# Transformer block with a mixture of experts: the stretch between attention and the expert tiles reordered, and an entry table laid out by slot

## The chip, the cores and the metric

The kernel runs on one core of a Trainium2 chip. The metric is the device time of one execution in microseconds (us), as the median of several runs. One core has five engines with a queue each, in order: TensorE (PE, matmuls and transposes; PEld is its weight load), VectorE (DVE), ScalarE (ACT), GpSimd (POOL), and SyncE (SP), which here only issues transfers. They wait for each other on semaphores.

## The reference, cut to what matters

```python
x = L0_attn_x                                             # (4, 256, 256)
h = layernorm(x) * (1 + ca) + sa
x = x + ga * attention(h)                                 # 16 heads of 16, ends in @ Wo + bo
h = layernorm(x) * (1 + cb) + sb
gate_logits = einsum('bsd,de->bse', h, gate_kernel)       # 8 experts
w, idx = top_k(gate_logits, 2); w = softmax(w)
h0, h1 = einsum('bsd,edm->bsem', h, w0), einsum('bsd,edm->bsem', h, w1)   # 256 -> 512
out = einsum('bse,bsem,emd->bsd', combine, silu(h0) * h1, wo)             # 512 -> 256
x = x + gb * out
```

The modulation vectors come from `silu(c) @ wmod`. All is float32; each row goes through its two chosen experts only in the kernel, since the other weights are zero.

## The kernel before

Four batches of 256 rows are handled as two blocks of 128 each. Attention runs batch by batch; the output projection and the routing of batch b - 1 are spread over the attention steps of batch b. For the last batch (b = 3) they come after attention, between the first expert tiles.

Every float32 product that needs accuracy is made of three matmuls (`three`, line 1195): each operand is split into a high part (ScalarE copies it to fp32r) and a low part (VectorE subtracts).

**Output projection of a batch.** `o_rows(b, qt)` transposes the attention output into PSUM, `divide` applies the denominators, `o_columns` transposes back, `split_o` (ScalarE, then VectorE) makes high and low, `project_o` multiplies, `residual` adds. All of it uses one PSUM bank, `ps_w`, and `take_w` makes TensorE wait until the last reader of that bank is done. `variance`, GpSimd's `rsqrt` and `normalise2` follow, then `h2_columns`, `keep_h2T` and `logits`.

**Routing.** `choose` takes the two best experts of each row; `exp_gap` (ScalarE) and `weigh` make the weights; `ranks` and `place` give each (row, expert) pair a slot in its expert's region of 1024 slots. `route` (GpSimd) scatters a 16-byte entry (row number, weight) per pair to the table `info_d` in DRAM with four indirect transfers per batch. The table stands by the position in the tile first and the block second, so `place` (lines 942 to 955) turns a slot into (slot % 128) * 65 + slot / 128. The padding entries are written once from `pad_info`.

**Tiles.** A tile is 128 slots of one expert. `counts`, `keep_count`, `plan`, `plan_rows` and `keep_plan` work out which expert and which block each tile has, once for the first NA = 5 tiles after three batches are routed (`plan_ok` 1) and once for the other 18 (`plan_ok` 2). Per tile j: SP loads the entries (`for_gather`, `tile_rows`, line 439), GpSimd gathers the rows (`gather`), TensorE transposes them (`columns_x`), ScalarE and VectorE split them (`keep_x`, `split_x`) and the expert's weights (`split_e`), `hidden` makes two halves of 512 columns, `silu` and `gate_up` join them, `columns_i` transposes, `keep_i` (VectorE, line 1097) copies to SBUF, `down` multiplies, `scale_y` weighs, `add_rows` adds to the sums in DRAM by an indirect transfer.

**Order.** It is written out by hand for each engine: VectorE lines 1127 to 1177, TensorE 1487 to 1521, ScalarE 767 to 788, GpSimd 596 to 614, SP 459 to 474. Each queue runs in that order. On GpSimd `gather(0)` to `gather(3)`, `rsqrt`, `keep_h2`, `route(3)`, `add_rows(0)` and `gather(4)` share one queue. On SP the second half of the output weights `wex` is loaded once the last residual is done (`load_wex(1)`).

## Time and profile before

| | us |
|---|---|
| median of 3 runs | 326.6 (323.76 to 328.17) |
| profiled execution, its own time | 324.06 |
| its span, first to last instruction | 322.3 |
| TensorE busy | 251.0 (78%) |
| VectorE busy | 221.5 (69%) |
| ScalarE busy | 135.2 (42%) |
| GpSimd busy | 130.9 (41%) |
| mean granted TensorE clock | 0.841 |

Shares are means over stages with different limits: attention runs to about 157 us, the expert tiles follow at a steady rate from about 210 us. Times in the rows are from the start of the span. A chain of waits is followed back from the last instruction, at each step to what released it. A granted clock of 1.00 is 2.4 GHz, 0.50 is 1.2 GHz.

### The profile page before, as it was taken

To read this page: it belongs to the slowest core of one execution; us is meant where nothing else is said; L and a number is where in the kernel's file an instruction comes from. 1 tells how busy PE (TensorE), PEld (TensorE's weight loads), DVE (VectorE), ACT (ScalarE), POOL (GpSimd) and SP (SyncE) were. 2 spreads that over 40 slices of the span, in tenths; PEclk is the share of its full clock that TensorE was granted. 3 is DMA by queue.
4 is the path that set the end of the run, shared out by engine and by line. 5 is a ranking of instruction groups with operands and counts; after the bars stand their busy time and mean duration, and the time that the engine had idled before them with its cause. 6 is when DMAs were issued, how large, how long until landed. Compare 5 with 4: busy or idle time off the path is not lost.

```text
span 322.3 us, 5021 instructions
## 1 busy us (share of the span) xinstructions
PE 251.0 (78%) x1528; PEld 193.3 (60%) x1528; DVE 221.5 (69%) x489; ACT 135.2 (42%) x189; POOL 130.9 (41%) x135
## 2 busy tenths in 40 slices
PE   6683694894886897767543979699999999999940
PEld 5562573553764464544322758488888888888830
DVE  2875578663678577655554789688888888888620
ACT  5661122533264234436323573336464655647100
POOL 5295130047301040141143316656556575665430
PEclk9997567567897559779857798799999999999995
DMA  6845534475681081046442920434353434434225
GB/s 218 271 116 137 141 97 120 151 293 172 170 290 65 4 295 35 33 116 249 152 145 66 306 89 1 66 83 71 80 93 58 97 61 92 69 82 80 40 31 146
DMA packets 33690, 39.32 MB, mean 122 GB/s; under 512 B 10928, under 2 KB 25856, under 8 KB 33600
## 3 DMA queue, kind: packets, MB, share of 16 engines
q1 hardware_dynamic: 26400, 25.19, 25.2%
q0 software_dynamic: 7200, 13.29, 19.0%
q10 hardware_dynamic: 64, 0.52, 0.4%
q8 instruction: 13, 0.21, 0.3%
q14 instruction: 13, 0.11, 0.1%
HBM read 25.80 MB, written 7.78 MB: 104 GB/s over the span
## 4 chain that ended last, share of the span: by engine, by line
PE 52%; DVE 17%; DMA 10%; issue 8%; POOL 6%; ACT 2%; SPq 1%; POOLq 1%; ACTq 0%; DVEq 0%
PE ps_t L1195 20%; PE ps_s L1482 11%; DMA xg<-h_rows,etg 5%; PE ps_s L1245 4%; PE ps_pv L1283 4%; DVE mx L862 3%; PE ps_pv L1473 3%; PE ps_t L1270 2%; POOL routed L561 2%; PE ps_s L1447 2%; PE ps_w L1195 2%; DMA w_raw<-L_attn_Wq 2%; PE ps_w L1292 1%; DVE stats L808 1%; DMA mixture_sums<-ys,ets 1%
## 5 line engine op out<-in xcount | busy, mean ns | idle before, releaser
L591 POOL DMA_INDIRECT mixture_sums<-ys,ets x23 | 47.5, 2064 | 42.1 <-DVE ys L1112 21.5
L1124 DVE TENSOR_TENSOR elo<-w,ehi 128x1024 fp32r<-128x1024 f32 x46 | 55.8, 1220 | 7.0 <-issue 6.0
L862 DVE TENSOR_REDUCE mx<-ps_s 128x2 f32<-128x512 f32 x64 | 41.1, 683 | 14.1 <-PE ps_s L1245 14.0
L753 ACT ACTIVATE ehi<-w 128x1024 fp32r x46 | 46.0, 1050 | 0.8 <-issue 0.8
L661 ACT ACTIVATE probs<-ps_t 128x1024 f32<-128x1024 f32 x32 | 31.8, 1025 | 33.9 <-PE ps_t L1270 33.9
L1482 PE MATMUL ps_s<-wex,iT 128*128 x184 | 45.2, 390 | 0.9 <-DVE iT L1100 0.9
L1195 PE MATMUL ps_t<-ehi,xhi 128*128 128x512 f32 x92 | 39.5, 429 | 0.0
L760 ACT ACTIVATE act<-ps_t 128x512 f32<-128x512 f32 x23 | 13.7, 597 | 56.7 <-PE ps_t L1195 56.7
L1482 PEld LDWEIGHTS ps_s<-wex,iT 128*128 128x128 f32 x184 | 34.3, 196 | 5.1 <-issue 1.1
L1195 PE MATMUL ps_t<-ehi,xlo 128*128 128x512 f32 x92 | 37.3, 405 | 0.0
L1195 PE MATMUL ps_t<-elo,xhi 128*128 128x512 f32 x92 | 37.0, 402 | 0.0
L1245 PE MATMUL ps_s<-ks,qs 64*128 64x256 f32 x128 | 24.8, 388 | 11.8 <-DVE mx L862 9.2
L561 POOL DMA_INDIRECT routed<-info,slot x16 | 16.1, 1008 | 36.1 <-DVE slot L954 32.5
L578 POOL DMA_INDIRECT xg<-h_rows,etg x23 | 24.7, 1075 | 14.0 <-DMA etg<-routed 7.7
L1245 PEld LDWEIGHTS ps_s<-ks,qs 64*128 64x128 f32 x128 | 17.2, 251 | 17.5 <-DVE mx L862 13.5
L1283 PE MATMUL ps_pv<-probs,va 128*32 128x256 f32 x256 | 21.5, 465 | 1.5 <-ACT probs L661 1.3
L505 POOL TENSOR_TENSOR rstd<-veps,mhalf 128x2 f32<-128x2 f32 x8 | 5.7, 718 | 39.8 <-DVE veps L810 39.8
L1195 PEld LDWEIGHTS ps_t<-ehi,xlo 128*128 128x128 f32 x92 | 18.0, 195 | 4.3
L1095 DVE TENSOR_TENSOR inter<-ps_t,act 128x512 f32<-128x512 f32 x23 | 15.9, 691 | 6.6 <-ACT act L760 4.5
L1270 PE MATMUL ps_t<-qs,ks 64*128 64x256 f32 x128 | 18.5, 389 | 2.3 <-ACT probs L661 1.2
L1195 PEld LDWEIGHTS ps_t<-elo,xhi 128*128 128x128 f32 x92 | 18.2, 198 | 3.3
L1195 PEld LDWEIGHTS ps_t<-ehi,xhi 128*128 128x128 f32 x92 | 18.3, 199 | 3.1
(171 smaller groups left out, 440.6 us busy)
## 6 DMA issues: line engine op xcount, KB each, us to landing
w<-L_ffn_w_kernel SPq DMA_DIRECT2D x16, 512.0 KB, 6.0
wex<-L_ffn_wo_kernel SPq DMA_DIRECT2D x8, 512.0 KB, 5.7
gates<-mod_scratch SPq DMA_DIRECT2D x4, 512.0 KB, 5.2
wmod_sb<-L_wmod SPq DMA_DIRECT2D x3, 512.0 KB, 4.8
qs<-qk SPq DMA_DIRECT2D x12, 128.0 KB, 2.5
ks<-qk SPq DMA_DIRECT2D x12, 128.0 KB, 4.1
qs<-qk POOLq DMA_DIRECT2D x12, 128.0 KB, 2.9
ks<-qk POOLq DMA_DIRECT2D x12, 128.0 KB, 3.7
```

The costliest lines, as they stand in the source:

```text
L561: nc.gpsimd.indirect_dma_start(out=info_d, out_offset=bass.IndirectOffsetOnAxis(ap=slot[:, t, c:c + 1], axis=0), in_=info[:, t, c, :], in_ ...
L578: nc.gpsimd.indirect_dma_start(out=xg[j % 4][:], out_offset=None, in_=h2_d[0:(B - 1) * L] if j < NA else h2_d, in_offset=bass.IndirectOffs ...
L591: nc.gpsimd.indirect_dma_start(out=acc_d, out_offset=bass.IndirectOffsetOnAxis(ap=ets[par][:, TOK:TOK + 1], axis=0), in_=ys[par][:], in_of ...
L661: nc.scalar.activation(probs[:, g % 4], ps_t[g % 2][:], ACT.Exp, scale=1.0 / DH).then_inc(exp_ok, 1)
L753: nc.scalar.activation(ehi[par][:, k, :], w01[:, bass.ds(e, 1), k, :], ACT.Copy).then_inc(ehi_ok, 1)
L862: nc.vector.reduce_max(mx[:, b % 2, qt, NG * hp + 2 * gg:NG * hp + 2 * gg + 2], ps_s[hp][:], AX.X).then_inc(mx_ok, 1)
L1124: nc.vector.tensor_tensor(elo[par][:, k, :], w01[:, bass.ds(e, 1), k, :].rearrange("p e f -> p (e f)"), ehi[par][:, k, :].bitcast(F32), AL ...
L1195: ins = nc.tensor.matmul(out, s, m, start=first and i == 0, stop=last and i == 2)
L1245: last = nc.tensor.matmul(ps_s[hp][:, i, :], qs[b % 3][r:r + HR, g, P * qt:P * qt + P], ks[b % 3][r:r + HR, g, :], start=True, stop=True)
L1270: last = nc.tensor.matmul(ps_t[g % 2][:, hp, L * kc:L * kc + L], ks[b % 3][r:r + HR, g, P * kc:P * kc + P], qs[b % 3][r:r + HR, g, :], sta ...
L1283: last = nc.tensor.matmul(ps_pv[r:r + 32, n % 2, :], va[:, b % 3, kc, h, :], probs[:, h // 2 % 4, h % 2, L * kc:L * kc + L], start=kc == 0 ...
L1482: last = nc.tensor.matmul(ps_y, iT[par][:, m, :], wex[:, bass.ds(e, 1), m, :], start=m == 0, stop=m == FC - 1)
```

## The change

- **Entry table by slot.** `info_d` is laid out in slot order. `place` ends in one cast instead of a cast, a shift, a mask and a combination. `tile_rows` reads 128 entries that lie together; the plan stores the first row (block times 128) instead of the block. `pad_info` has 65 partitions with 128 entries instead of 128 with 65, and shares SBUF with `h2r`, so `normalise2(0)` waits for its transfer.
- **Last batch's projection in own banks.** `o_rows` goes to the two halves of `ps_t[0]`, `o_columns` and `project_o` to the halves of `ps_t[1]`; `take_w` is not called for them. `project_o` and `hidden` can be issued in halves. `rden` has a column set for each half.
- **Order.** Both `o_rows` and `divide` come first, then `counts` and the plan, cut in two (`tile_experts`, `tile_blocks`) around `split_o`. Residual, variance, `normalise2`, `h2_columns`, `logits`, `choose`, `ranks`, `weigh` and `place` of the last batch move up, around tile 0 and 1. ScalarE does `split_o` before it waits for the plan, `keep_h2T` and `exp_gap` before `silu(0)`. GpSimd's `rsqrt` moves ahead of `gather(1)`. The second plan moves up by about one tile.
- **`keep_i` moves from VectorE to ScalarE**, at the end of each loop pass, for all tiles.

```diff
@@ -120,11 +120,11 @@
...
         olo = at("olo", [P, KC, L], F32R, late + 24576)
-        rden = sb("rden", [P, HEADS], F32)
-
+        rden = sb("rden", [P, QT, HEADS], F32)
+
+        pad_info = at("pad_info", [NB, P, ENT], I32, top[0])
         h2r = sb("h2r", [P, QT, D], F32)
         info = sb("info", [P, QT, 2, ENT], I32)
-        pad_info = sb("pad_info", [P, NB, ENT], I32)
         h2T = sb("h2T", [P, KC, L], F32)
@@ -144,9 +144,6 @@
...
         slotf = sb("slotf", [P, QT, 2], F32)
-        slot_n = sb("slot_n", [P, QT, 2], U32)
-        slot_b = sb("slot_b", [P, QT, 2], U32)
-        slot_p = sb("slot_p", [P, QT, 2], U32)
         slot = sb("slot", [P, QT, 2], U32)
@@ -186,6 +183,18 @@
...
         ps_plan = [ps_s[0][:, 0, :], ps_w]
+        ps_or = [ps_t[0][:, qt, :] for qt in range(QT)]
+        ps_oc = ps_t[1][:, 0, :].rearrange("p (k t) -> p k t", k=KC)
+        ps_po = ps_t[1][:, 1, :].rearrange("p (t n) -> p t n", t=QT)
+
+        def o_place(b, qt):
+            return ps_or[qt] if b == B - 1 else ps_w[:]
+
+        def oc_place(b):
+            return ps_oc if b == B - 1 else ps_wk
+
+        def po_place(b):
+            return ps_po if b == B - 1 else ps_wk
@@ -403,7 +412,7 @@
...
             sp.dma_start(h2_d[B * L:B * L + P], h2T[:].rearrange("p k t -> p (k t)")).then_inc(pad_out, 16)
-            sp.dma_start(info_d.rearrange("(p r) c -> p r c", p=P), pad_info[:]).then_inc(pad_out, 16)
+            sp.dma_start(info_d.rearrange("(r p) c -> r p c", p=P), pad_info[:]).then_inc(pad_out, 16)
@@ -438,8 +447,8 @@
-                blk = sp.value_load(tblock_i[0:1, j:j + 1], min_val=0, max_val=NB - 1)
-                return info_d.rearrange("(p r) c -> p r c", p=P)[:, bass.ds(blk, 1), :]
+                first = sp.value_load(tblock_i[0:1, j:j + 1], min_val=0, max_val=P * (NB - 1))
+                return info_d[bass.ds(first, P), :]
@@ -448,13 +457,13 @@
...
                     sp.wait_ge(xg_in[j % 2], 16 * (j // 2))
-                sp.dma_start(etg[j % 2][:].unsqueeze(1), tile_rows(j)).then_inc(etg_in[j % 2], 16)
+                sp.dma_start(etg[j % 2][:], tile_rows(j)).then_inc(etg_in[j % 2], 16)
...
                     sp.wait_ge(y_added[j % 2], 16 * (j // 2))
-                sp.dma_start(ets[j % 2][:].unsqueeze(1), tile_rows(j)).then_inc(ets_in[j % 2], 16)
+                sp.dma_start(ets[j % 2][:], tile_rows(j)).then_inc(ets_in[j % 2], 16)
@@ -527,7 +536,7 @@
...
             link(nc.gpsimd.memset(pad_info[:], 0))
-            nc.gpsimd.iota(pad_info[:, :, TOK], [[0, NB]], base=B * L, channel_multiplier=1).then_inc(pad_ok, 1)
+            nc.gpsimd.iota(pad_info[:, :, TOK], [[1, P]], base=B * L, channel_multiplier=0).then_inc(pad_ok, 1)
             nc.gpsimd.memset(h2T[:], 0.0).then_inc(pad_ok, 1)
@@ -597,8 +606,8 @@
...
             gather(0)
+            rsqrt(1, B - 1)
             gather(1)
-            rsqrt(1, B - 1)
             gather(2)
@@ -671,7 +680,7 @@
...
                     act.wait_ge(wo_ps, b)
-                nc.scalar.activation(ohi[:], ps_wk, ACT.Copy).then_inc(ohi_ok, 1)
+                nc.scalar.activation(ohi[:], oc_place(b), ACT.Copy).then_inc(ohi_ok, 1)
@@ -759,26 +768,35 @@
+            def keep_i(j):
+
+                act.wait_ge(i_ps, j + 1)
+                if j >= 2:
+                    act.wait_ge(y_ps, j - 1)
+                nc.scalar.activation(iT[j % 2][:].rearrange("p m t -> p (m t)"), ps_i, ACT.Copy).then_inc(iT_ok, 1)
+
             def split_ahead(j):
+            split_o(B - 1)
             act.wait_ge(plan_ok, 1)
...
             e = [expert(0), expert(1), expert(2)]
-            split_o(B - 1)
             split_e(0, e[0])
...
             keep_x(0)
+            keep_h2T(B - 1)
+            exp_gap(B - 1)
+            silu(0)
             keep_x(1)
-            silu(0)
             split_e(2, e[2])
             silu(1)
-            keep_h2T(B - 1)
+            keep_i(0)
             keep_x(2)
             split_ahead(0)
-            exp_gap(B - 1)
+            keep_i(1)
             for j in range(1, NT):
@@ -786,6 +804,8 @@
...
                     split_ahead(j)
+                if j + 1 < NT:
+                    keep_i(j + 1)
@@ -870,23 +890,23 @@
-                o = ps_w[:].rearrange("p (h c) -> p h c", h=HEADS)
+                o = o_place(b, qt).rearrange("p (h c) -> p h c", h=HEADS)
                 dve.wait_ge(tr1_ps, QT * b + qt + 1)
-                link(nc.vector.reciprocal(rden[:], o[:, :, DH]))
+                link(nc.vector.reciprocal(rden[:, qt, :], o[:, :, DH]))
                 nc.vector.tensor_tensor(on[:, qt, :].rearrange("p (h d) -> p h d", h=HEADS), o[:, :, 0:DH],
-                                        rden[:].unsqueeze(2).broadcast_to([P, HEADS, DH]),
+                                        rden[:, qt, :].unsqueeze(2).broadcast_to([P, HEADS, DH]),
                                         ALU.mult).then_inc(on_ok, 1)
...
                 dve.wait_ge(ohi_ok, b + 1)
-                nc.vector.tensor_tensor(olo[:], ps_wk, ohi[:].bitcast(F32), ALU.subtract).then_inc(olo_ok, 1)
+                nc.vector.tensor_tensor(olo[:], oc_place(b), ohi[:].bitcast(F32), ALU.subtract).then_inc(olo_ok, 1)
...
                 ga = gates[:, GA, b, :].unsqueeze(1).broadcast_to([P, QT, D])
-                link(nc.vector.tensor_tensor(on[:], ps_wk, ga, ALU.mult))
+                link(nc.vector.tensor_tensor(on[:], po_place(b), ga, ALU.mult))
                 s = xs[:, QT * b:QT * b + QT, :]
@@ -897,6 +917,8 @@
...
                     dve.wait_ge(h2T_ps, b)
+                else:
+                    dve.wait_ge(pad_out, 48)
                 for t in range(QT):
@@ -947,12 +969,7 @@
...
                 link(nc.vector.tensor_reduce(slotf[:], hot[:], AX.X, ALU.add))
-
-                link(nc.vector.tensor_copy(slot_n[:], slotf[:]))
-                link(nc.vector.tensor_scalar(slot_b[:], slot_n[:], 7, None, ALU.logical_shift_right))
-                link(nc.vector.tensor_scalar(slot_p[:], slot_n[:], P - 1, None, ALU.bitwise_and))
-                nc.vector.scalar_tensor_tensor(out=slot[:], in0=slot_p[:], scalar=float(NB), in1=slot_b[:],
-                                               op0=ALU.mult, op1=ALU.add).then_inc(slot_ok, 1)
+                nc.vector.tensor_copy(slot[:], slotf[:]).then_inc(slot_ok, 1)
@@ -962,7 +979,7 @@
-            def plan(n):
+            def tile_experts(n):
@@ -972,6 +989,8 @@
...
                 link(nc.vector.tensor_reduce(texp[:], pick[:], AX.X, ALU.add))
+
+            def tile_blocks(n):
@@ -981,7 +1000,7 @@
...
                                                     op0=ALU.mult, op1=ALU.add))
-                nc.vector.tensor_scalar(tblock[:], tblock[:], NB - 1.0, None, ALU.min)
+                nc.vector.tensor_scalar(tblock[:], tblock[:], NB - 1.0, float(P), ALU.min, ALU.mult)
                 nc.vector.tensor_scalar(texp[:], texp[:], NE - 1.0, None, ALU.min).then_inc(plan_col, 1)
@@ -1094,11 +1113,6 @@
-            def keep_i(j):
-                par = j % 2
-                dve.wait_ge(i_ps, j + 1)
-                nc.vector.tensor_copy(iT[par][:].rearrange("p m t -> p (m t)"), ps_i).then_inc(iT_ok, 1)
-
             def split_x(j):
@@ -1124,42 +1138,42 @@
+            divide(B - 1, 0)
+            divide(B - 1, 1)
             keep_count(0, 0.0)
-            plan(0)
-            divide(B - 1, 0)
+            tile_experts(0)
+            split_o(B - 1)
+            tile_blocks(0)
             keep_plan(0)
-            dve.wait_ge(plan_ok, 1)
-            divide(B - 1, 1)
-            split_o(B - 1)
-            keep_taken()
-            split_e(0, expert(0))
             residual(B - 1)
-            split_x(0)
             dve.wait_ge(x2_ok, B)
             variance(1, B - 1)
+            keep_taken()
+            dve.wait_ge(plan_ok, 1)
+            split_e(0, expert(0))
+            normalise2(B - 1)
+            split_x(0)
             split_e(1, expert(1))
+            e = [expert(2), expert(3)]
+            choose(B - 1)
             split_x(1)
-            e = [expert(2), expert(3)]
-            normalise2(B - 1)
             gate_up(0)
-            gate_up(1)
-            keep_i(0)
-            split_x(2)
-            split_e(2, e[0], [0])
-            choose(B - 1)
-            split_e(2, e[0], range(1, KC))
             weigh(B - 1)
             place(B - 1)
+            split_e(2, e[0], [0])
+            gate_up(1)
+            split_e(2, e[0], range(1, KC))
+            split_x(2)
+            keep_count(1, P - 1.0)
             scale_y(0)
-            keep_i(1)
-            split_e(3, e[1])
-            keep_count(1, P - 1.0)
+            tile_experts(1)
+            tile_blocks(1)
+            split_e(3, e[1], [0])
+            keep_plan(1)
+            split_x(3)
             gate_up(2)
-            split_x(3)
-            plan(1)
+            split_e(3, e[1], range(1, KC))
             scale_y(1)
-            keep_i(2)
-            keep_plan(1)
             split_e(4, expert(4))
@@ -1169,15 +1183,7 @@
...
                 if j + 3 < NT:
-                    e = expert(j + 3)
-                    split_e(j + 3, e, [0])
-                if j + 1 < NT:
-                    keep_i(j + 1)
-                if j + 3 < NT:
-                    split_e(j + 3, e, range(1, KC))
-
-
-
+                    split_e(j + 3, expert(j + 3))
@@ -1287,32 +1293,39 @@
...
                 pe.wait_ge(oT_ok, 2 * (b + 1))
-                take_w()
+                if b < B - 1:
+                    take_w()
+                    w_reader[0] = (on_ok, QT * b + qt + 1)
+                o = o_place(b, qt)
                 for n in range(HEADS // 4):
-                    last = nc.tensor.transpose(ps_w[:, P * n:P * n + P], oT[:, n, P * qt:P * qt + P], ident[:])
+                    last = nc.tensor.transpose(o[:, P * n:P * n + P], oT[:, n, P * qt:P * qt + P], ident[:])
                 last.then_inc(tr1_ps, 1)
-                w_reader[0] = (on_ok, QT * b + qt + 1)
...
                 pe.wait_ge(on_ok, QT * (b + 1))
-                take_w()
+                if b < B - 1:
+                    take_w()
+                    w_reader[0] = (olo_ok, b + 1)
+                o = oc_place(b)
                 for k in range(KC):
                     for qt in range(QT):
-                        last = nc.tensor.transpose(ps_wk[:, k, P * qt:P * qt + P], on[:, qt, P * k:P * k + P], ident[:])
+                        last = nc.tensor.transpose(o[:, k, P * qt:P * qt + P], on[:, qt, P * k:P * k + P], ident[:])
                 last.then_inc(tr2_ps, 1)
-                w_reader[0] = (olo_ok, b + 1)
-
-            def project_o(b):
+
+            def project_o(b, halves=range(QT)):
                 pe.wait_ge(olo_ok, b + 1)
-                take_w()
+                if b < B - 1:
+                    take_w()
+                    w_reader[0] = (x2_ok, b + 1)
                 pe.wait_ge(wsplit_ok, 4)
-                for qt in range(QT):
+                o = po_place(b)
+                for qt in halves:
                     for k in range(KC):
                         c = slice(P * qt, P * qt + P)
-                        last = three(ps_wk[:, qt, :], (ohi[:, k, c], olo[:, k, c]),
+                        last = three(o[:, qt, :], (ohi[:, k, c], olo[:, k, c]),
                                      (whi[:, 3, k, :], wlo[:, 3, k, :]), k == 0, k == KC - 1)
-                last.then_inc(wo_ps, 1)
-                w_reader[0] = (x2_ok, b + 1)
+                if QT - 1 in halves:
+                    last.then_inc(wo_ps, 1)
@@ -1450,19 +1463,21 @@
-            def hidden(j):
+            def hidden(j, halves=(0, 1)):
                 par = j % 2
-                pe.wait_ge(xlo_ok, j + 1)
-                if j >= 2:
-                    pe.wait_ge(inter_ok, j - 1)
-                pe.wait_ge(elo_ok, KC * j + KC)
-                for n in range(2):
+                if 0 in halves:
+                    pe.wait_ge(xlo_ok, j + 1)
+                    if j >= 2:
+                        pe.wait_ge(inter_ok, j - 1)
+                    pe.wait_ge(elo_ok, KC * j + KC)
+                for n in halves:
                     for k in range(KC):
...
                                      (ehi[par][:, k, f], elo[par][:, k, f]), k == 0, k == KC - 1)
-                last.then_inc(hid_ps, 1)
+                if 1 in halves:
+                    last.then_inc(hid_ps, 1)
@@ -1484,27 +1499,29 @@
+            o_rows(B - 1, 0)
+            o_rows(B - 1, 1)
             counts(B - 1)
-            o_rows(B - 1, 0)
+            o_columns(B - 1)
+            project_o(B - 1, [0])
             plan_rows(0)
-            o_rows(B - 1, 1)
-            o_columns(B - 1)
-            project_o(B - 1)
+            project_o(B - 1, [1])
             pe.wait_ge(plan_ok, 1)
-            pe.wait_ge(oT_ok, 2 * B)
-            pe.wait_ge(exp_ok, NG * B)
             columns_x(0)
             e = expert(0)
+            h2_columns(B - 1)
+            hidden(0, [0])
+            logits(B - 1)
+            hidden(0, [1])
             columns_x(1)
-            hidden(0)
+            ranks(B - 1)
+            pe.wait_ge(x2_ok, B)
             hidden(1)
-            h2_columns(B - 1)
             columns_i(0)
+            counts(B)
             columns_x(2)
-            logits(B - 1)
             pe.wait_ge(wex_in, 16 * NE)
             down(0, e)
-            ranks(B - 1)
             for j in range(1, NT):
@@ -1513,8 +1530,6 @@
...
                 if j == 1:
-                    counts(B)
-                if j == 2:
                     plan_rows(1)
```

## Rows read from the trace of the kernel before

**Rows 1.** Chain of waits by time, the end: start us, length us, what

```profile
209.68 0.44 PE ps_pv L1473 x4
...
297.60 2.77 PE ps_t L1195 x12
300.37 0.22 PE ps_s L1447 x2
300.59 1.73 PE ps_s L1482 x8
302.32 0.44 PE ps_pv L1473 x4
```

**Rows 2.** Same view, the way into tile 0

```profile
164.60 3.32 DMA routed<-info,slot
...
171.38 4.29 DMA xg<-h_rows,etg
...
175.80 0.68 PE ps_s L1447 x2
```

**Rows 3.** Same view, the last batch's routing up to tile 4

```profile
189.35 0.10 DVE lg L914
...
191.11 0.08 DVE picked L926
...
194.50 0.04 DVE slot L954
...
202.43 3.36 DMA xg<-h_rows,etg
...
205.83 0.62 PE ps_s L1447 x2
206.46 3.22 PE ps_s L1482 x8
```

**Rows 4.** Timeline of TensorE: start, length, what, [idle time before, releaser]

```profile
191.34 0.31 PE L1359 MATMUL ps_w<-picked,ones_bf 128*128 128x8 bf16 x6 [1.38 <-DVE picked L926]
```

**Rows 5.** Windows: sum, busy PE, PEld, DVE, ACT, POOL, clock, DMA share, GB/s

```profile
175.80:182.00 6.20, 5.17 (x14) 3.94 (x15) 4.35 (x10) 2.05 (x3) 2.43 (x2) 0.50 0.77 245
...
192.00:193.00 1.00, 0.66 (x3) 0.69 (x4) 0.93 (x5) 0.84 (x1) 0.00 (x0) 0.65 0.05 16
```

**Rows 6.** Chain of waits, after the first and around the second place

```profile
112.69 0.61 DVE mx L862
...
139.85 0.18 DVE slot_b L952
...
140.43 0.18 DVE rden L875
```

**Rows 7.** Same view, GpSimd at the start

```profile
21.81 0.43 POOL h2T L531
```

**Rows 8.** Timeline of VectorE, end of the residual and one steady tile

```profile
173.05 0.69 DVE L891 TENSOR_TENSOR xs<-on,xs 128x512 f32<-128x512 f32 x1
...
213.53 0.69 DVE L1095 TENSOR_TENSOR inter<-ps_t,act 128x512 f32<-128x512 f32 x1
214.14 0.41 DVE L1105 TENSOR_TENSOR xlo<-ps_s,xhi 128x256 fp32r<-128x256 f32 x1
```

**Rows 9.** Timeline of ScalarE, second routing and one steady tile

```profile
190.04 1.28 ACT L687 ACT_TABLE_LOAD   x1
191.34 0.20 ACT L687 ACTIVATE edlt<-dlt 128x2 f32<-128x2 f32 x1
...
213.40 0.38 ACT L742 ACTIVATE xhi<-ps_s 128x256 fp32r<-128x256 f32 x1
213.77 2.01 ACT L753 ACTIVATE ehi<-w 128x1024 fp32r x2
218.06 0.60 ACT L760 ACTIVATE act<-ps_t 128x512 f32<-128x512 f32 x1 [2.28 <-PE ps_t L1195]
```

**Rows 10.** Timeline of GpSimd, the gather ahead of the last scatters

```profile
186.69 1.01 POOL L578 DMA_INDIRECT xg<-h_rows,etg  x1 [1.85 <-DMA etg<-routed]
```

## Prediction

> **What bounds the kernel now.** I read the page's slices first (VectorE and TensorE trade the lead until slice 20, after which TensorE is at 9 tenths), then the chain of waits in order of time, then the timeline of each engine from 155 to 225 us, and last the windows for the granted clock. From 209.68 us on the chain is TensorE alone: from `columns_i(3)` to `columns_i(21)` are 18 expert tiles, (302.32 - 209.68) / 18 = 5.15 us each, and the pieces of one tile (2.77 for `hidden`, 0.22, 1.73, 0.44) add up to 5.16: TensorE never waits there [rows 1]. So the end moves only if this train starts sooner (its first `columns_i` at 209.68) or if its period grows.
>
> Ahead of it the bound is no engine but a string of hand-offs: the slots of batch 2 and the scatter of its entries, the load of a tile's entries, the gather of its rows, and TensorE starting on tile 0 at 175.80 [rows 2]. Then comes the same string for the last batch: logits chosen from 189.35 on, slots at 194.66, four scatters and one `add_rows` on GpSimd, and only then `gather(4)`, whose rows land 3.36 us after 202.43, where TensorE has stood idle for 2.9 us [rows 3]. I keep two marks: A = tile 0's rows are there (175.80) and C = 209.68.
>
> Between A and C TensorE loses time in two ways. Idle: 1.38 us for `picked` [rows 4], 2.9 for tile 4's rows, and 1.0 + 0.5 + 0.5 in three short waits of the same timeline, 6.3 us. Half clock: the granted clock is 0.50 (1.2 GHz) for the 6.2 us after A, after 4.3 us in which TensorE had nothing to do; it falls again within 192 to 193, after the idle 1.38 and a short burst [rows 4, 5]; and after the idle 2.9, where eight matmuls of `down(2)` take 3.22 instead of 1.73 [rows 1, 3]. These cost about 3.0 + 1.7 + 1.7 = 6.4 us against the full clock (half of each slow stretch of 6.1, 3.4 and 3.4 us). 12.7 us in all are there to be won.
>
> **Part 1: slots without conversion.** The entry table in slot order needs one cast where four operations stood. Three leave, from 139.85 to 140.43, 0.58 us [rows 6]. `place` runs three times before A. After `place(0)` the next maximum (112.69) and after `place(1)` the next `divide` (140.43) follow in the chain without a gap, and `place(2)` itself sends the scatter: 3 x 0.58 = 1.7 us off A. After `place(3)` the same 0.6 comes off the slots of the last batch. In the plan one multiply is folded into the clamp, so that step costs nothing. The last batch's wait is not on A.
>
> The table's padding is now written from 65 partitions with 512 words, where 128 partitions had 260. GpSimd's fill and `iota` stand in the chain at 21 us, just ahead of the fill of `h2T`, also 512 words, 0.43 us [rows 7]. No row has the new shape: it costs between 0 and 0.43 us more for the fill; the `iota` stays below the same. I take 0.25 for both, since a fill of 260 words can't be free. The new wait of `normalise2(0)` for `pad_out` comes at about 100 us, and that transfer is issued before 60: nothing, and if it were late, VectorE's whole queue would stand behind it. Net: A comes 1.45 to 1.7 us earlier; I take 1.6, 174.2.
>
> Entries are now neighbours in memory. The loads have the same 128 pieces of 16 bytes, so I leave them alone; for the scatters see the rivals.
>
> **Part 2: the output projection in its own banks.** `o_rows` writes two banks, so both go at once, no longer each behind a `divide`; `counts` moves behind them and the plan is cut in two around `split_o`; ScalarE does `split_o` before it waits for the plan. Walking the queues with the durations of before, the residual ends near 168 instead of 173.7 [rows 8], and `plan_ok` comes near 165.7 (it came near 164.1; the `o_rows` and divides now ahead of it cost 2.5 us, the earlier start gives 1 back), 0.6 us before the scatter lands, 164.60 + 3.32 - 1.6 = 166.3 [rows 2]: A is still set by the scatter. If the plan came 1 us later than this, A would slip by 0.4, not more than about 2 with my worst reading. GpSimd now does `rsqrt` before `gather(1)`, which delays tile 1 by 0.9 us; it is not wanted before 181.
>
> What the earlier residual buys: variance, `normalise2` and the logits of the last batch no longer lie behind tiles 0 and 1. From A = 174.2: `columns_x(0)` and `h2_columns` to 175.5, split and `keep_h2T` to 176.1, half of `hidden(0)` at half clock 2.77 (2 x 2.77 / 2 [rows 1]) less overlap to 178.7, logits 1.0 to 179.7, `choose` 189.35 to 191.19 = 1.84 to 181.5. Then `hidden(0)`'s second half ends at 181.5 too.
>
> **Part 3: the price.** ScalarE now runs `exp_gap(3)` before `silu(0)`. That needs `dlt`, 181.0; 0.2 for the exponential; then the table load for Silu, 1.28, to 182.5; `silu(0)` 0.60, `keep_x(1)` 0.38 [rows 9], VectorE's `split_x(1)` 0.41 [rows 8]: `hidden(1)` starts at 183.9, where TensorE is free from 182.3. That is a new idle of 1.6 us, longer than the 1.38 after which the clock fell before [rows 4]. I therefore count a second slow stretch, 1.7 us. Before, the loads of a table lay where no matmul waited for them, so this cost is new.
>
> One rule speaks against this change. In the trace the load of 190.04 took 1.28 us and the exponential behind it began 0.02 us after it [rows 9]. The Trainium skill (ScalarE: Activation LUTs, What ACT_TABLE_LOAD costs) puts a switch at about 2.66 us, load and drain; by it the new wait would be 1.4 us longer, and the forecast 1.4 us higher. The trace does not show the drain, so I leave it out of the sum.
>
> VectorE goes on with `gate_up(0)` 0.69 [rows 8], `weigh` and `place`, about 1.7 without the three operations: slots at 186.3 instead of 194.66. GpSimd must first issue `gather(3)`, whose entries landed behind the second half of `wex` at 186.69 [rows 10]; that load starts 1.7 us earlier with A, so 185 to 186.1. Scatters from 186.5, then `add_rows(0)`, then `gather(4)`: its rows landed 205.79 - 194.66 = 11.1 us after the slots [rows 3], so 197.6. TensorE wants them at 200 to 202: the 2.9 us idle go, and the slow stretch after it.
>
> TensorE from 183.9: `hidden(1)` and `hidden(2)` with `columns_i(0)`, `down(0)`, `columns_i(1)` between; `plan_rows(1)` waits 0.5 for VectorE, and `hidden(3)` 0.7 for the split weights, plus some 0.5 around `keep_i(0)` on ScalarE.
>
> **The sum.** A: -1.6. Idle after A: 6.3 before; after, 0.6 (h2's split) + 1.6 + 0.5 + 0.5 + 0.7 = 3.9: -2.4. Half clock: 6.4 before; after, about 5.2 us slow at the start, 2.6, and 1.7 at 184: 4.3, -2.1. The extra projection work is the same on both sides. Sum -6.1; I round to -5.7, since a half-known order loses a few tenths at each hand-over. The profiled execution took 324.06 us; 1.8 of that lies outside its span of 322.3, and so it becomes 318.4; the median of the runs shown is 326.6, 0.8% above it, giving 320.9, called 321.0 (1.7% less).
>
> **Part 4: `keep_i` on ScalarE.** Per tile ScalarE has 0.60 + 0.38 + 2.01 = 3.0 us and idles 2.28 before `silu` [rows 9]; VectorE's copy becomes 0.6 us there, 3.6 of 5.15. It sits last in its loop, behind the split: `silu` starts 3.3 us after `columns_i(j)`, so `keep_i(j+1)` is done at 7.2, and `down(j+1)` wants it at 5.15 + 0.44 + 2.77 + 0.22 = 8.6. Hidden, with 1.4 us to spare. VectorE's copy leaves and is worth nothing, since TensorE is the bound.
>
> **Rivals.**
> (a) The forecast: 321.0, alone 319.5 to 323.
> (b) The clock holds through the 1.6 us at 184, and the tenths aren't lost: -1.7 and some tenths more, 318.8 to 319.5. For: single gaps of that size earlier at full clock. Against: [rows 4, 5].
> (c) Gain half eaten: the plan, now behind both divides, is later than the scatter (+1 to 2 at A), or the new chain over the table load is 1.4 longer. 323 to 325. For: margins of 0.6 us and of nothing, on paths with ten hand-overs each. Against: both begin earlier than I need.
> (d) Slower: `keep_i` on ScalarE enters the period. It decides from 1.4 us of delay per tile; then each 0.1 more costs 18 x 0.1 = 1.8 us, so 0.5 more cost 9 and give 330. For: it stands behind 2 us of split. Against: 1.5 us of idle are left per tile.
> (e) Neighbouring 16-byte entries written by several scatters get in each other's way. A bears it in full, the last batch has 2 to 4 us cover. Scatter landing is 3.32 us now [rows 2]; twice that is +3.3, 324.5. It would have to be +6 for no gain.
> (f) The change brings more: both clock falls at the start shrink because TensorE has project and transposes at 158 to 167 and no idle before hidden(1): -9, 317.
>
> **Chances.** (a) 0.42, (b) 0.22, (c) 0.14, (d) 0.04, (e) 0.06, (f) 0.12. About 2% can be told from no change here. Faster by over 2% is below 320.1: (b), (f) and a fifth of (a): 0.42. Slower: (d) and a tail of (e): 0.06. Within 2%: 0.52. The range leaves out (d) and the ends: 316.5 to 325.
>
> **What would show it.** `slot` three operations shorter, A at 174 to 174.5; slots of batch 3 at 186 to 187; `columns_x(4)` without idle; the clock at 0.5 after 184 for (a), 1.0 for (b); period still 5.15 and ScalarE's idle before `silu` at about 1.6, or (d). The forecast fails if `hidden(1)` waits well over 1.6, if A doesn't move, or if the period grows.

## The result, and the profile after

The ratio of the changed kernel to the one before is 0.985, with a 95% interval of 0.982 to 0.989: 1.5% faster, or 321.8 us against the 326.6 shown (forecast: 321.0). It compares the quick executions of each kernel, those within 1.5% of its fastest, which are 6 of 20 for the changed kernel and 17 of 20 for the one before. Over all twenty, the changed kernel ran from 318.1 to 331.0 us and the one before from 323.0 to 329.4, and the medians are 324.95 and 325.09 us. So the ratio says 1.5% faster, and the median of all says no gain. The changed kernel spreads wider, and the experiments come back to that.

| | before | after |
|---|---|---|
| profiled execution, own time, us | 324.06 | 323.18 |
| its span | 322.3 | 321.4 |
| TensorE busy | 251.0 | 248.6 (77%) |
| VectorE busy | 221.5 | 206.3 (64%) |
| ScalarE busy | 135.2 | 144.5 (45%) |
| GpSimd busy | 130.9 | 130.1 (40%) |
| mean granted clock | 0.841 | 0.836 |

The two profiled executions lie only 0.9 us apart, less than the ratio says and more than the medians do; they tell where the time went. The chain of waits after (start us, length us, what), from the last scatter of batch 2 on:

```profile
159.53 1.02 POOL routed L570
...
163.39 6.08 DMA routed<-info,slot
...
173.07 3.61 DMA xg<-h_rows,etg
...
176.82 0.66 PE ps_s L1460 x2
...
186.91 3.02 PE ps_t L1201 x12
...
202.87 3.81 DMA mixture_sums<-ys,ets
...
207.45 4.23 DMA mixture_sums<-ys,ets
...
212.45 5.70 DMA mixture_sums<-ys,ets
...
229.05 3.82 DMA mixture_sums<-ys,ets
...
236.09 5.15 DMA xg<-h_rows,etg
...
241.28 0.44 PE ps_s L1460 x2
```

Two things differ from [rows 1, 2]. The last scatter of batch 2 starts earlier (163.39 against 164.60) but takes 6.08 us to land where it took 3.32, so A comes at 176.82, 1.0 us later than before instead of 1.6 earlier. And from 202.87 to 236 the chain is no longer TensorE: it is a string of adds to `mixture_sums`, each waiting for the landing of the one before. From 241.28 on it is TensorE again.

Timeline of TensorE after (start, length, engine, line, what, [idle before, releaser]):

```profile
184.70 0.30 PE L1372 MATMUL ps_w<-picked,ones_bf 128*128 128x8 bf16 x6 [0.41 <-DVE picked L948]
...
186.91 0.47 PE L1201 MATMUL ps_t<-ehi,xhi 128*128 128x512 f32 x1 [1.68 <-issue]
...
203.71 0.44 PE L1460 MATMUL ps_s<-ident,xg 128*128 128x128 f32 x2 [0.81 <-DMA xg<-h_rows,etg]
```

The wait for `picked` is 0.41 instead of 1.38 [rows 4], the wait for tile 4's rows 0.81 instead of 2.92, and the new idle time ahead of `hidden(1)` is 1.68. ScalarE shows what it is made of:

```profile
183.97 0.20 ACT L696 ACTIVATE edlt<-dlt 128x2 f32<-128x2 f32 x1 [4.44 <-DVE dlt L942]
184.19 1.28 ACT L769 ACT_TABLE_LOAD   x1
185.49 0.60 ACT L769 ACTIVATE act<-ps_t 128x512 f32<-128x512 f32 x1
185.98 0.38 ACT L751 ACTIVATE xhi<-ps_s 128x256 fp32r<-128x256 f32 x1
...
219.47 0.60 ACT L769 ACTIVATE act<-ps_t 128x512 f32<-128x512 f32 x1 [1.80 <-PE ps_t L1201]
```

GpSimd shows the last batch's routing: its `gather(3)` waits 7.47 us for entries that were issued behind the second half of `wex`, and so is done 2.1 us after the slots (188.93):

```profile
189.02 2.04 POOL L587 DMA_INDIRECT xg<-h_rows,etg  x1 [7.47 <-DMA etg<-routed]
191.36 1.92 POOL L570 DMA_INDIRECT routed<-info,slot  x1 [0.30 <-issue]
```

The windows (us; busy PE, PEld, DVE, ACT, POOL; granted clock; DMA share; GB/s) show that the clock held through the idle 1.68:

```profile
184.00:186.00 2.00, 0.82 (x18) 0.49 (x16) 0.54 (x4) 1.97 (x4) 0.00 (x0) 1.00 1.03 359
186.00:188.00 2.00, 1.08 (x5) 0.94 (x6) 1.51 (x7) 2.00 (x4) 0.00 (x0) 1.00 0.94 334
```

`columns_i(3)`, mark C, comes at 205.78 instead of 209.52, 3.7 us earlier. But from `columns_i(3)` to `columns_i(22)` it now takes 99.10 us instead of 97.56 (304.88 - 205.78, 307.08 - 209.52): 1.5 of the 3.7 us are given back in the steady part. What GpSimd waits for in the window 205 to 315, first before, then after (engine, line, waited for: us in total, times, longest):

```profile
POOL mixture_sums L591 <- DVE ys L1112: 21.5, 12, 3.0
POOL mixture_sums L591 <- DMA mixture_sums<-ys,ets: 14.0, 8, 2.1
```

```profile
POOL mixture_sums L600 <- DMA mixture_sums<-ys,ets: 23.9, 13, 3.0
POOL mixture_sums L600 <- DVE ys L1126: 11.9, 6, 2.9
```

By this view, most adds before waited for their own rows (`ys`); after, most wait for the add before them. But the kernel before was already close to a tie. Two of its adds, one of each kind, in GpSimd's timeline:

```profile
236.69 2.19 POOL L591 DMA_INDIRECT mixture_sums<-ys,ets  x1 [1.62 <-DVE ys L1112]
247.05 2.14 POOL L591 DMA_INDIRECT mixture_sums<-ys,ets  x1 [1.71 <-DMA mixture_sums<-ys,ets]
```

Both started 0.77 us behind the landing of the add before them, as did 14 of the 22 that have one before them (four more within 0.86). From the third add to the twentieth, all but one also came 0.74 to 0.84 us behind their own rows. Which wait ended last was mostly decided by less than 0.1 us.

### The profile page after: what moved, and what is told of

The parts are those of the page before. It is cut to its first block, busy times and chain, and to the rows that moved or that the text cites. A ratio compares the mean times of both kernels' runs of the same rounds, so it can differ in the third digit from the quotient of the medians.

```text
span 321.4 us, 5025 instructions
## 1 busy us (share of the span) xinstructions
PE 248.6 (77%) x1528; PEld 191.5 (60%) x1528; DVE 206.3 (64%) x454; ACT 144.5 (45%) x210; POOL 130.1 (40%) x135
## 4 chain that ended last, share of the span: by engine, by line
PE 42%; DMA 19%; DVE 17%; issue 9%; POOL 6%; ACT 3%; SPq 1%; POOLq 1%; ACTq 0%; DVEq 0%
PE ps_t L1201 15%; DMA mixture_sums<-ys,ets 9%; PE ps_s L1497 7%; PE ps_pv L1289 4%; PE ps_s L1251 4%; DVE mx L882 4%; DMA routed<-info,slot 3%; DMA xg<-h_rows,etg 3%; PE ps_t L1276 2%; PE ps_w L1301 2%; PE ps_pv L1488 2%; PE ps_w L1201 2%; POOL routed L570 2%; DMA w_raw<-L_attn_Wq 1%; PE ps_w L1343 1%
## 5 line engine op out<-in xcount | busy, mean ns | idle before, releaser
L600 POOL DMA_INDIRECT mixture_sums<-ys,ets x23 | 45.3, 1971 | 45.0 <-DMA mixture_sums<-ys,ets 23.9
L1138 DVE TENSOR_TENSOR elo<-w,ehi 128x1024 fp32r<-128x1024 f32 x46 | 54.4, 1221 | 6.6 <-issue 4.9
L1497 PE MATMUL ps_s<-wex,iT 128*128 x184 | 43.8, 381 | 1.2 <-ACT iT L776 1.2
L1201 PE MATMUL ps_t<-ehi,xhi 128*128 128x512 f32 x92 | 38.7, 421 | 2.2 <-issue 1.7
L1497 PEld LDWEIGHTS ps_s<-wex,iT 128*128 128x128 f32 x184 | 33.2, 190 | 5.4 <-issue 1.7
L1201 PE MATMUL ps_t<-elo,xhi 128*128 128x512 f32 x92 | 36.3, 395 | 0.0
L1251 PEld LDWEIGHTS ps_s<-ks,qs 64*128 64x128 f32 x128 | 17.4, 252 | 17.3 <-DVE mx L882 12.8
L1201 PEld LDWEIGHTS ps_t<-ehi,xhi 128*128 128x128 f32 x92 | 17.6, 191 | 5.3 <-issue 2.5
```

The lines of the kernel that those rows point to most:

```text
L600: nc.gpsimd.indirect_dma_start(out=acc_d, out_offset=bass.IndirectOffsetOnAxis(ap=ets[par][:, TOK:TOK + 1], axis=0), in_=ys[par][:], in_of ...
L1138: nc.vector.tensor_tensor(elo[par][:, k, :], w01[:, bass.ds(e, 1), k, :].rearrange("p e f -> p (e f)"), ehi[par][:, k, :].bitcast(F32), AL ...
L1201: ins = nc.tensor.matmul(out, s, m, start=first and i == 0, stop=last and i == 2)
L1251: last = nc.tensor.matmul(ps_s[hp][:, i, :], qs[b % 3][r:r + HR, g, P * qt:P * qt + P], ks[b % 3][r:r + HR, g, :], start=True, stop=True)
L1497: last = nc.tensor.matmul(ps_y, iT[par][:, m, :], wex[:, bass.ds(e, 1), m, :], start=m == 0, stop=m == FC - 1)
```

## The experiments

Two questions stood open. Why did A come later: the entry table (neighbouring 16-byte entries, rival (e)), or only one execution's chance? And what gave back time after C: the chain of adds, `keep_i` on ScalarE, or chance? "Landing" is the view of one tile's instructions: least, median and most from issue to landing of the four scatters of a batch. C is `columns_i(3)`, "train" the time from it to `columns_i(22)`, a "link" the mean time from one add to the next, from the second to the last (before: 5.14 us; after: 5.16). Ratios are made as above; medians are of all executions. All diffs are against the changed kernel unless said; those of e10, e11 and e12 are against e9, e10 and e11. Profiles differ in when attention ends: the first scatter of batch 2, mark S, starts between 157.0 (e5) and 163.2 (e3). So A and C are also given as distances from S (before: A - S = 15.1, C - S = 48.8; after: 17.3 and 46.3).

**e1: the changed kernel again.**

> The changed kernel once more, for a second profile beside the other runs. All theories: scatters of the entry table land late again (medians of the four batches near 10, 7.5, 5.5 and 3.1 us, where before had 5.4, 5.5, 3.5 and 2.1), tile 0's rows near 176.8 us, the scalar load for Silu again between the last batch's exponential and hidden(1), which starts about 1.7 us late at full clock. Time 0.98 to 0.99 of before, with a wider spread than before's.

Ratio 0.988 (0.982 to 0.994), median 321.91 us, against 323.46 for the kernel before in the same session. Median landing of batches 0 to 3: 8.7, 9.0, 4.9, 3.2 us. C 205.43 (A - S = 16.3, C - S = 44.7), train 102.1; 19 of 22 adds were released by the landing of the add before, and a link took 5.42 us. The late scatters are not chance, and the train's loss was larger here than in the first profile.

**e2: the new order with the old table.** `place`, `tile_rows`, the plan's clamp and `pad_info` are as before:

```diff
-                nc.vector.tensor_copy(slot[:], slotf[:]).then_inc(slot_ok, 1)
+                link(nc.vector.tensor_copy(slot_n[:], slotf[:]))
...
-                return info_d[bass.ds(first, P), :]
+                return info_d.rearrange("(p r) c -> p r c", p=P)[:, bass.ds(blk, 1), :]
```

> The changed kernel with the entry table of before (position first, 1040 bytes between neighbouring slots, four operations at the end of place, padding from 128 partitions); order, banks and keep_i stay changed. Theory N (neighbouring 16-byte entries land late): medians of scatter landing return to about 5.4, 5.5, 3.5, 2.1 us, the last scatter of batch 2 lands near 168 instead of 169.5, tile 0's rows come near 175.3, TensorE's steady train starts about 1.5 us sooner than in the changed kernel; ratio to before 0.975 to 0.983. Rival C (they land late because they are issued earlier, into the transfer of the output weights): landing stays near 10, 7.5, 5.5, and with three operations more in place the kernel is 0.6 to 1.5 us slower than the changed one, ratio 0.987 to 0.992.

Ratio 0.985 (0.978 to 0.993), median 322.63, above the 0.975 to 0.983 that was expected. This trace has no landing times for the scatters. But SP's first load of entries, which waits for them among others, starts 3.4 us after the last scatter of batch 2 did (165.70 - 162.33), where it took 7.2 us in after (170.55 - 163.39) and 4.4 in before (168.99 - 164.60). A 171.77 (A - S = 13.3 instead of 17.3), C 202.98 (C - S = 44.5), but train 101.1, with 18 adds released by the landing of the add before and a link of 5.36. An A that lies 4 us nearer to S bought nothing that the ratio shows: half clock up to about 187 took a part of it before C, the train the rest.

**e3: the old order with the new table** (the kernel before with the part "entry table by slot" alone):

```diff
-                link(nc.vector.tensor_copy(slot_n[:], slotf[:]))
-                link(nc.vector.tensor_scalar(slot_b[:], slot_n[:], 7, None, ALU.logical_shift_right))
...
+                nc.vector.tensor_copy(slot[:], slotf[:]).then_inc(slot_ok, 1)
```

> The kernel before with only the entry table by slot (one cast, contiguous loads, padding from 65 partitions). Theory N: attention 1.1 us sooner, but scatters land 2 to 4 us later, so tile 0's rows come 1 to 1.5 us later than before and the kernel is at 1.000 to 1.006 of before. Rival C: scatters as before, three times 0.6 us gained, ratio 0.993 to 0.996.

Ratio 1.004 (1.001 to 1.007), median 324.62 against 323.46. Landing 7.4, 7.2, 4.9, 2.5 against 5.4, 5.5, 3.5, 2.1 before. A - S is 16.4, C - S 49.8. The three operations saved per `place` don't pay for slower scatters: the table alone is no gain, and what the changed kernel gains is the new order's.

**e4: 208 bytes between neighbouring slots.** Ranks are counted in steps of 13 entries, so that `place` needs two operations and slots of one tile lie 208 bytes apart (rows of padding spread to match):

```diff
-            link(nc.gpsimd.memset(upper[:], 1.0))
+            link(nc.gpsimd.memset(upper[:], 13.0))
...
-                return info_d[bass.ds(first, P), :]
+                return info_all[bass.ds(first, 13 * P), :].rearrange("(p r) c -> p r c", r=13)[:, 0:1, :]
```

> The changed kernel with a table in which neighbouring slots are 208 bytes apart (13 entries), so that no two share a piece of 64 bytes, but two or three share 512. Two operations at the end of place, two more in the plan, pad rows 640 instead of 128 with eight more fills early: only the landing of the scatters is read from it. If sharing a piece of 64 bytes is the cause, the landing medians are those of before (5.4, 5.5, 3.5, 2.1 us); if nearness within 512 bytes or the order of addresses is, they stay at or near 10, 7.5, 5.5, 3.1. Rival C: they also stay.

323.06 us, one execution; with five times the padding rows it is read for its landings alone. The landing of batch 0's scatters (least, median, most), in the order before, after, e4:

```profile
DMA to landing us min/median/max: 4.4/5.4/5.9
```

```profile
DMA to landing us min/median/max: 6.8/10.0/12.1
```

```profile
DMA to landing us min/median/max: 4.0/5.0/5.3
```

All batches of e4: 5.0, 5.9, 3.8, 2.2, near those of the old table (5.4, 5.5, 3.5, 2.1). The landing that ends batch 2, in the chain of waits, is 3.08 us, against 6.08, 4.83, 4.82, 5.15 and 4.62 in the five kernels with 16 bytes (after, e1, e3, e5, e7) and 3.32, 3.34, 3.76 and 2.76 in before, e6, e8 and e9. e4 keeps the new order and e3 the old one, and e4's `place` has two operations where the changed kernel has one. So it is the distance of 16 bytes that costs, not the order. Where between 16 and 208 bytes it ends was not tried.

**e5: a second table of sums.** Adds of odd tiles go to a table of their own, so an add waits only for the last but one. The output leaves the odd tiles out:

```diff
-                if j:
-                    pool.wait_ge(y_added[1 - par], 16 * ((j + 1) // 2))
+                if j >= 2:
+                    pool.wait_ge(y_added[par], 16 * (j // 2))
...
-                    out=acc_d, out_offset=bass.IndirectOffsetOnAxis(ap=ets[par][:, TOK:TOK + 1], axis=0),
+                    out=(acc_d, acc2_d)[par], out_offset=bass.IndirectOffsetOnAxis(ap=ets[par][:, TOK:TOK + 1], axis=0),
```

> The changed kernel, but the odd tiles add their rows into a second table of sums, which is not added to the output (the odd tiles' contributions are left out), so that an add waits only for the add two tiles back. Theory K (the chain of adds, one after the other, has become a bound: in the changed kernel's profile 14 of 22 adds waited for the landing of the one before, with 8 in before, and the train of tiles needs 99.1 us from columns_i(3) to columns_i(22) where before needs 97.6): TensorE's train runs at 5.15 us per tile again, 97.6 us, no waits for gathered rows in it; the time falls by 2 to 6 us to about 0.972 to 0.980 of before, and its spread shrinks. Rival P (the rest of the expected gain was lost in the stretch itself): the time stays at 0.985 to 0.99.

Median 318.92 us (316.2 to 321.3), against 324.31 for the kernel before in the same session; the profiled one took 316.23. The ratio, 0.984 (0.979 to 0.989), can't be told from the changed kernel's 0.985, and lies above the 0.972 to 0.980 expected; what the second table changes is the typical execution. C 201.58 (attention was early here; C - S = 44.6 as in e1), train 97.61, no wait for gathered rows, and the chain is TensorE alone as in [rows 1]:

```profile
205.17 1.73 PE ps_s L1500 x8
206.90 0.44 PE ps_pv L1491 x4
207.34 2.77 PE ps_t L1204 x12
```

**e6: the kernel before with the second table of sums** (the same part of the output left out):

```diff
-                    pool.wait_ge(y_added[1 - par], 16 * ((j + 1) // 2))
+                if j >= 2:
+                    pool.wait_ge(y_added[par], 16 * (j // 2))
```

> The kernel before with the same second table for the odd tiles (their contributions are left out of the output). Theory K: before, the adds had slack (12 of 22 waited for VectorE's rows), so at most 1 us is gained, 0.996 to 1.000 of before. If instead the adds always cost the same, it gains as much as the run with the new order.

Ratio 0.990 (0.985 to 0.995), median 322.63 against 324.31; C 207.94 (C - S = 48.3), train 97.92. That is 0.5 to 1%, more than expected by the ratio. Its train is not shorter than the 97.56 of the one profile of before, so the gain lies in executions other than the profiled one, or ahead of C. The near tie in the adds of before would fit the first, but no run shows it; this stays open.

**e7: `keep_i` back on VectorE**, between the halves of the weights' split:

```diff
+            def keep_i(j):
+                par = j % 2
+                dve.wait_ge(i_ps, j + 1)
+                nc.vector.tensor_copy(iT[par][:].rearrange("p m t -> p (m t)"), ps_i).then_inc(iT_ok, 1)
...
-                    split_e(j + 3, expert(j + 3))
+                    e = expert(j + 3)
+                    split_e(j + 3, e, [0])
+                if j + 1 < NT:
+                    keep_i(j + 1)
```

> The changed kernel with keep_i back on VectorE, between the halves of the weight split as before. If its move to ScalarE is worth nothing (TensorE's own pieces fill the 5.15 us either way), the ratio to before stays within 0.983 to 0.991, like the changed kernel's. If ScalarE's queue holds back the train, it gets faster (below 0.980); if VectorE is too full at the entry, slower (above 0.993).

Ratio 0.988 (0.982 to 0.995), median 322.38; C 206.99 (C - S = 45.4), train 97.91, link 5.15. The interval covers the changed kernel's own: where `keep_i` runs makes no difference that can be measured.

**e8: the old distance of 1040 bytes, in two operations.** As e4 with steps of 65, so that nothing of the reading side changes from before:

```diff
+                link(nc.vector.tensor_scalar(slot_b[:], slotf[:], 1.0 / (P * NB), -127.0 / 256.0, ALU.mult, ALU.add))
+                nc.vector.scalar_tensor_tensor(out=slot[:], in0=slot_b[:], scalar=-float(P * NB - 1), in1=slotf[:],
+                                               op0=ALU.mult, op1=ALU.add).then_inc(slot_ok, 1)
```

> The changed kernel with the table of before (1040 bytes between neighbouring slots), but reached by two operations at the end of place where before has four (ranks counted in steps of 65, one rounding to the block, one combination). Scatters land as in before (last batch near 2.1, batch 2 near 1.7 to 3.5 us), place is 0.4 us shorter each time than in the run with the old table: columns_i(3) at 202 to 203, where the changed kernel has 205.8. Theory K: the chain of adds takes most of it back, 0.978 to 0.985 of before. Rival P: the gain goes through, 0.974 or below.

Ratio 0.992 (0.987 to 0.997), worse than the 0.978 to 0.985 expected; the median, 325.17, is above the 324.31 of before in the same session. A 173.07 (A - S = 14.7) and C 201.75 (C - S = 43.4), as early as in e5, but train 103.0 against 97.6. The chain of waits from 198 us to the end holds no TensorE piece; it is adds only. The first lines are the chain of waits, with the slowest link, and the next two are TensorE's and GpSimd's waits, 200 to 310 and 205 to 315:

```profile
198.00 5.22 DMA mixture_sums<-ys,ets
...
274.62 6.46 DMA mixture_sums<-ys,ets
```

```profile
PEld ps_s L1465 <- DMA xg<-h_rows,etg: 8.5, 17, 1.3
```

```profile
POOL mixture_sums L605 <- DMA mixture_sums<-ys,ets: 40.2, 19, 4.7
```

TensorE's weight loads wait 17 times for gathered rows, 8.5 us in all, because `gather(j+4)` stands on GpSimd behind `add_rows(j)`, which waits for the landing of `add_rows(j-1)`. A link took 5.49 us, longer than TensorE's 5.15. The next run takes this same kernel and changes only the table that the odd tiles add to.

This execution's clock also fell after the new idle time ahead of `hidden(1)`, which the profile of after did not show (TensorE, then the window after it):

```profile
182.56 0.47 PE L1206 MATMUL ps_t<-ehi,xhi 128*128 128x512 f32 x1 [1.69 <-issue]
```

```profile
184.00:186.00 2.00, 2.00 (x7) 1.52 (x6) 1.86 (x6) 0.00 (x0) 0.20 (x1) 0.50 0.34 95
```

**e9: e5 and e8 together** (second table of sums, 1040 bytes in two operations; odd tiles' sums left out of the output).

> The run with two operations and 1040 bytes between neighbouring slots, with the second table of sums for the odd tiles (their contributions are left out of the output). It shows what the old pitch is worth when the chain of adds holds nothing back. Theory K with N: scatters land 2 us sooner than in the run with two sums and contiguous entries (316.23 to 321.29, median 318.9), so the time is 1 to 2 us below that, 317 to 318, and TensorE's train again takes 97.6 us from columns_i(3) to columns_i(22). If tile 0's rows are no longer what the stretch waits for (VectorE's queue is), it stays at 318 to 319.

Ratio 0.988 (0.978 to 0.999), median 317.58 (315.8 to 319.4), where before had 323.56 in the same session; A - S = 13.6, C - S = 43.0, C 204.03, train 97.58. GpSimd's waits in 205 to 315:

```profile
POOL second_sums L608 <- DVE ys L1134: 16.3, 9, 3.4
POOL mixture_sums L608 <- DVE ys L1134: 13.9, 9, 1.6
```

The adds wait for their rows, and the train is again TensorE's. The pair e8 and e9 is the decisive one: one kernel, the same way to C (C - S = 43.4 and 43.0), and only the table for the odd tiles differs (with its own fill at the start). The train falls from 103.0 to 97.6 us, the median from 325.17 to 317.58 and the spread from 11 to 4 us. By medians e9 is 1.3 us below e5, but their intervals overlap: what the quick scatters are worth without the chain of adds is not settled.

**e10: e9, and `exp_gap(3)` behind `silu(0)` and `keep_x(1)`.**

```diff
             keep_h2T(B - 1)
-            exp_gap(B - 1)
             silu(0)
             keep_x(1)
+            exp_gap(B - 1)
```

> As the run before in this list, but ScalarE runs the last batch's exponential behind silu(0) and keep_x(1) instead of ahead of them, so the load for Silu lies in the wait for hidden(0), and two loads come behind keep_x(1) (odd tiles' contributions are left out). The idle of TensorE ahead of hidden(1), 1.68 us in all profiles of the new order at full clock, shrinks to 0.3 or less. If that idle is on the path that sets the end, the time falls by about 1 us (half of the idle may come back behind the second load, at silu(1)); if the routing of the last batch is, it stays.

Median 318.25 (312.6 to 322.4), no ratio. ScalarE's timeline:

```profile
183.95 0.60 ACT L777 ACTIVATE act<-ps_t 128x512 f32<-128x512 f32 x1 [4.93 <-PE ps_t L1209]
...
184.84 1.28 ACT L704 ACT_TABLE_LOAD   x1
186.13 0.20 ACT L704 ACTIVATE edlt<-dlt 128x2 f32<-128x2 f32 x1
...
188.25 1.28 ACT L777 ACT_TABLE_LOAD   x1
189.55 0.60 ACT L777 ACTIVATE act<-ps_t 128x512 f32<-128x512 f32 x1
```

and TensorE's:

```profile
185.38 0.47 PE L1209 MATMUL ps_t<-ehi,xhi 128*128 128x512 f32 x1 [0.66 <-issue]
...
190.88 1.34 PE L1505 MATMUL ps_s<-wex,iT 128*128 x5 [1.62 <-ACT iT L784]
```

The idle time ahead of `hidden(1)` is 0.66, not the 0.3 or less expected. It was 1.68 in after, but only 0.77 in e9, this run's base, where TensorE ran at half clock until after 184 and so came later itself. The edit thus took 0.11 us off this wait; no run shows what it takes off at full clock. The second table load now stands ahead of `silu(1)` and `keep_i(0)`, and `down(0)` waits 1.62 instead of e9's 0.48. The cost moved to a later wait; nothing was gained.

**e11: e10, and the entries for `gather(3)` loaded ahead of the second half of `wex`.**

```diff
             keep_x2(B - 1)
+            for_gather(3)
             load_wex(1)
-            for_gather(3)
```

> As the run before in this list, and SP loads tile 3's entries ahead of the second half of the output weights instead of behind it (odd tiles' contributions are left out). In the changed kernel gather(3) waited 7.5 us for these entries, till 189.02, with the slots of the last batch ready at 188.93 behind it in GpSimd's queue. Expected: gather(3) before 182, the scatters right behind the slots, tile 4's rows never waited for; the time falls by 0 to 1 us, since both were ready together.

Ratio 0.988 (0.983 to 0.994), median 318.62. `gather(3)` goes at 179.21 instead of 189.02 in after (186.90 in e10), and now the scatters wait for the slots:

```profile
188.44 1.77 POOL L578 DMA_INDIRECT routed<-info,slot  x1 [8.24 <-DVE slot L979]
```

C 205.77 (C - S = 45.6, against 44.0 in e10): no gain. In this profile the clock also fell behind the idle time ahead of `down(0)`, 1.76 us here: it was 0.50 from 192 to 194, where e10's stayed at 1.00 behind 1.62.

**e12: e11 with the single table of sums**, so that the output is complete: can the three edits together beat the changed kernel?

```diff
-                if j >= 2:
-                    pool.wait_ge(y_added[par], 16 * (j // 2))
+                if j:
+                    pool.wait_ge(y_added[1 - par], 16 * ((j + 1) // 2))
```

> The same order as the run before in this list, with a single table of sums, so a complete kernel. Theory K: columns_i(3) near 200, 9 us ahead of before's 209.5, but the adds follow each other at 5.3 to 5.5 us instead of 5.15 and the end comes no sooner than in the changed kernel: 0.98 to 0.99 of before. Rival P: the gain of the entry goes through, 0.972 or below.

Median 325.63 (317.1 to 328.7), where e11, which differs in the second table alone, had 318.62 and before had 323.56 in the same session; no ratio. Attention ended late in this profile (S = 162.83), so C came at 207.19 (C - S = 44.4); still the train took 101.67, with 19 adds released by the landing of the add before and a link of 5.40. The chain of adds takes back what the entry gives. No complete kernel beat the changed one.

**What the single chain does, all together.** For the kernels with one table of sums:

| kernel | C - S | C | train | last `columns_i` | adds released by the landing of the one before |
|---|---|---|---|---|---|
| e8 | 43.4 | 201.75 | 103.0 | 304.8 | 19 of 22 |
| e4 | 44.1 | 205.59 | 100.7 | 306.2 | 16 |
| e2 | 44.5 | 202.98 | 101.1 | 304.1 | 18 |
| e12 | 44.4 | 207.19 | 101.7 | 308.9 | 19 |
| e1 | 44.7 | 205.43 | 102.1 | 307.5 | 19 |
| e7 | 45.4 | 206.99 | 97.9 | 304.9 | 13 |
| after | 46.3 | 205.78 | 99.1 | 304.9 | 13 |
| before | 48.8 | 209.52 | 97.6 | 307.1 | 8 |
| e3 | 49.8 | 212.99 | 98.3 | 311.3 | 15 |

The shorter the way from S to C, the longer the train: from 45.4 us up the train takes 97.6 to 99.1, below 45 it takes 100.7 to 103.0, except where the second table of sums sets it free (e5 97.61, e9 97.58, e10 97.55). In after, one more add (at 202.87) started 0.77 us behind the landing of the one before, though the trace names the landing of entries; with it e5's expectation counts 14.

Whole times say the same, as medians of all executions:

| order | one table of sums | second table for odd tiles |
|---|---|---|
| new, two operations (e8, e9) | 325.17 | 317.58 |
| new, with the edits of e10 and e11 (e12, e11) | 325.63 | 318.62 |
| before (before, e6) | 324.31 | 322.63 |

The second table is worth 7.6 and 7.0 us in the new order and 1.7 in the old one; only e12 and e11, and before and e6, ran in one session.

## Why the prediction was right, and where it was wrong

The time (321.0 forecast, 321.8 by the ratio) and the case (within 2%, a gain of 1.5%) came as forecast, by the ratio. By the medians of all twenty nothing was gained: against the 326.6 shown that is 326.5 us, above the range of 316.5 to 325. And three of the steps did not come as forecast, and partly cancelled.

- **A, "174.2": wrong.** It came at 176.82. The first scatter did start 1.2 us earlier (159.53 against 160.74), near the 1.6 of the sum (that much also lies within what attention varies), but the landing of the last grew from 3.32 to 6.08. This is rival (e), at 0.06 far too low; its size, "twice that is +3.3", was well put (+2.8). The failed step is the sum's "A: -1.6": it has no term for the landing of the scatters and leaves that to rival (e). e3 and e4 show the cause.
- **Residual "near 168", `plan_ok` "near 165.7": right**, at 168.03 and about 165.5. The projection in its own banks did what it says, and A is still set by the scatter.
- **Idle ahead of `hidden(1)`, "1.6": right** at 1.68, made of the parts named. The trace again shows no time behind the load: `silu` starts 0.02 us after it ended. The Trainium skill (ScalarE: Activation LUTs, What ACT_TABLE_LOAD costs) puts a switch at about 2.66 us; an estimate by that figure would make the idle time about 3.1. This trace doesn't agree, and neither do the two loads of e10, with 0.01 and 0.02 us from their end to the next operation.
- **"I count a second slow stretch, 1.7 us": wrong for the profile of after**, where the clock stayed at 1.00, as in rival (b), and right for e8, where it fell after 1.69 us of idle time. Behind the same 1.68 to 1.69 us it held in after, e1 and e7 and fell in e8 and e4. The row could not decide it, and the runs don't either.
- **Slots of batch 3 "at 186.3"**: 188.93, late by 2.6, which is A's miss passed on. "Tile 4's 2.9 us go": 0.81 are left, the same miss.
- **From A to C: right.** The sum took 2.4 us of idle time and 2.1 of half clock out of it, 4.5 in all. It measured 33.72 before and 28.96 after, 4.8 less, although the clock held and the rows of tile 4 were late: those two partly cancel.
- **The period "still 5.15": wrong, and the main miss.** It reads "the end moves only if this train starts sooner or if its period grows", and then lets the period grow only through `keep_i` (d). The period did grow, through GpSimd: add, landing, add. The profile of before could have told it. Eight of its 22 adds already waited for the one before, and the landings of 4.3 to 4.4 us with 0.77 to the next issue give 5.1 to 5.2 per tile, as much as TensorE's 5.15. A queue that is just as slow as the bound has no slack: when TensorE starts earlier, every link over 5.15 us holds it back. The term left out is 1.5 us in the profile of after, 4.5 in e1.
- **`keep_i` "hidden, with 1.4 us to spare": right.** ScalarE idles 1.80 ahead of `silu` (forecast 1.6), and e7 shows no difference.

Two errors of the sum, A (+2.6) and the train (+1.5), were thus met by a clock that held (-1.7), and by executions quicker than the profiled one. That the total agrees is in good part luck.

The Trainium skill (DMA: Bandwidth & Descriptors, Rules for kernel authors) says of accumulating transfers that one must wait for the semaphore of the other where they touch the same bytes, since a write that lands in between is lost. That is why the chain can't be cut by leaving out the wait, and why e5 used a second table. No run here tried adds without the wait.

The chain also makes the changed kernel's executions spread wider, as far as the pairs show it: with the second table alone added, the spread fell from 11.1 us (e8, 12 executions) to 3.6 (e9, 6), and from 11.6 (e12, 6) to 8.1 (e11, 12). Still open is why a link takes 4.5 us at one tile and 6.5 to 7.3 at another (in e1 and e8 about every fourth is long). A complete kernel with two tables of sums was not tried. It needs the two to be joined at the end, and no run prices that.
